# Attention's front: two stores and four loads of k issued from ScalarE's queue, and 24 constant loads issued after the second span's maxima

## What was changed

K0's two stores of its hi part are issued by ScalarE right after it wrote them, and group 0's four main k loads by ScalarE after its read of v's second half. SyncE no longer waits for k's stores before group 0's rest stores. The constants' 24 loads move from before the q and k stores to behind `max_rows(1)`.

```diff
+        def queue_k_main(queue, g):
+            for at, cols in ((0, KEYS[0]), (MAIN, KEYS[1])):
+                queue_rows(queue, k[:, g, :, cols], at, 1, K_MAIN, g, cols, main_loaded[g])
...
-            const.load(sp, w, const_loaded)
...
                 for n, slot in ((nq, 0), (nk, 0), (nk, 2), (nq, 1), (nk, 1)):
-                    store_part(n, slot, main_stored[n])
+                    if f > 0 or (n, slot) not in ((nk, 0), (nk, 2)):
+                        store_part(n, slot, main_stored[n])
                 if f > 0:
                     max_rows(0)
                 sp.wait_ge(main_stored[nq], 32)
                 load_q_main(both[0])
-                sp.wait_ge(main_stored[nk], 48)
-                load_k_main(both[0])
+                if f > 0:
+                    sp.wait_ge(main_stored[nk], 48)
+                    load_k_main(both[0])
                 for n, slot in ((nq, 3), (nq, 2), (nk, 3)):
                     store_part(n, slot, rest_stored[n])
                 load_q_main(both[1])
+                sp.wait_ge(main_stored[nk], 48)
                 load_k_main(both[1])
...
             max_rows(1)
+            const.load(sp, w, const_loaded)
             for j in range(SPANS):
                 if 0 < j < SPANS - 1:
                     max_rows(j + 1)
...
-                    read(job, parts[:, QK.index(job), 0, :], ps[PAIR_OF[job]][:, :])
+                    n = QK.index(job)
+                    read(job, parts[:, n, 0, :], ps[PAIR_OF[job]][:, :])
+                    if job == K0:
+
+                        act.wait_ge(act_read, K0 + 1)
+                        for slot in (0, 2):
+                            nc.scalar.dma_start(qk_parts[1, 0:NH // 2, slot, :, :], parts[:, n, 0, :])\
+                                .then_inc(main_stored[n], 16)
...
+            act.wait_ge(k_edges_loaded, 16 * 2)
+            act.wait_ge(main_stored[QK.index(K0)], 48)
+            queue_k_main(nc.scalar, 0)
```

More of the change, by code:

```diff
@@ L285, in attention, with queue_rows @@
         half_of, group_of = (lambda j: j // NG), (lambda j: j % NG)
+        def queue_rows(queue, tile, at, which, runs, g, cols, loaded):
+            for first, count in runs:
+                queue.dma_start(tile[at:at + count * HD, :, :],
+                                qk_parts[which, g * GH:(g + 1) * GH, first:first + count, :, cols]
+                                .rearrange("h a d t -> (a d) h t")).then_inc(loaded, 16)
+                at += count * HD
+        def queue_k_main(queue, g):
+            for at, cols in ((0, KEYS[0]), (MAIN, KEYS[1])):
+                queue_rows(queue, k[:, g, :, cols], at, 1, K_MAIN, g, cols, main_loaded[g])
         @block.sync
@@ L313, in load_rows @@
             def load_rows(tile, at, which, runs, g, cols, loaded):
[L315 to L319, removed]
+                queue_rows(sp, tile, at, which, runs, g, cols, loaded)
             def load_k_main(g):
-                for at, cols in ((0, KEYS[0]), (MAIN, KEYS[1])):
-                    load_rows(k[:, g, :, cols], at, 1, K_MAIN, g, cols, main_loaded[g])
+                queue_k_main(sp, g)
             def load_k_rest(g):
```

## What the kernel has to compute

```python
def _L0_attn_a_ref(x, wq, wk_a, wk_b, wv_a, wv_b, wo):      # DIM 256, NH 16 heads, HD 16
    q = (x @ wq.T).reshape(b, s, NH, HD).transpose(0, 2, 1, 3)
    k = (x @ wk_a.T @ wk_b.T).reshape(b, s, NH, HD).transpose(0, 2, 1, 3)
    v = (x @ wv_a.T @ wv_b.T).reshape(b, s, NH, HD).transpose(0, 2, 1, 3)
    q = _apply_decoupled_rope(q, cosf, sinf, DROPE)
    k = _apply_decoupled_rope(k, cosf, sinf, DROPE)
    scores = jnp.einsum('bhqd,bhkd->bhqk', q, k) / np.float32(np.sqrt(HD))
    attn = jax.nn.softmax(scores, axis=-1)
    out = jnp.einsum('bhqk,bhkd->bhqd', attn, v)
    out = out.transpose(0, 2, 1, 3).reshape(b, s, NH * HD)
    return out @ wo.T
...
x = x + _L0_attn_a_ref(_layernorm(x, axis=-1), ...)     # the stage of this change
x = x + _L0_ffn_ref(_layernorm(x, axis=-1), ...)
x = x + _L0_attn_b_ref(_layernorm(x, axis=-1), ...)     # a selective scan
x = x + _L0_ffn_ref(_layernorm(x, axis=-1), ...)
```

## The kernel as it stood

| part of the span (us) | what runs there | PE busy | DMA share |
|---|---|---|---|
| 0 to 42 | norm, projections, stores and loads of the parts | 22.84 | 0.66 |
| 42 to 68 | units alone, first maxima | 13.19 | 0.58 |
| 82 to 140 | scores, exponentials, units | 56.35 of 58 | 0.28 |

### Profiler output for the unedited kernel

One profiled execution on the slowest core, in us unless ns is written; L12 is line 12 of the kernel. 1 busy time (PEld: TensorE's weight loads), 2 busy tenths in 40 slices (PEclk: granted clock), 3 DMA queues, 4 the chain that ended last, 5 costly groups with the idle time before them and its releaser, 6 DMA issues. The chain is left out here.

```text
span 580.5 us, 7030 instructions; the slowest of 8 cores (570.3 to 580.5 us)
## 1 busy us (share of the span) xinstructions
PE 472.0 (81%) x2254; PEld 203.4 (35%) x2268; DVE 441.1 (76%) x529; ACT 374.7 (65%) x746; POOL 238.1 (41%) x231
## 2 busy tenths in 40 slices
PE   2935699999999999879877568788877889795696
PEld 2420022222222222164453334444433455352453
DVE  4639878988989872384465579858999999999553
ACT  1320177778778789604237499959999998884042
POOL 3140100003103000014011567768998999997240
PEclk9985589999999999875766667676888969999769
DMA  8568383031130000000006604423340340000002
GB/s 185 138 182 203 99 213 75 17 73 39 41 74 5 21 19 17 6 0 0 0 1 111 145 2 90 90 6 89 74 91 19 72 91 1 1 2 0 1 0 72
DMA packets 31337, 34.33 MB, mean 59 GB/s; under 512 B 8068, under 2 KB 21621, under 8 KB 31301
## 3 DMA queue, kind: packets, MB, share of 16 engines
q1 hardware_dynamic: 31301, 33.89, 25.9%
HBM read 23.96 MB, written 7.50 MB: 54 GB/s over the span
## 5 line engine op out<-in xcount | busy, mean ns | idle before, releaser
L603 ACT ACTIVATE attn_probs<-attn_p 128x512 f32<-128x512 f32 x256 | 132.5, 624 | 66.4 <-PE attn_p L693 52.2
L517 DVE TENSOR_REDUCE attn_maxima<-attn_p 128x1 f32<-128x1024 f32 x128 | 150.0, 1217 | 26.5 <-PE attn_p L681 24.4
L1125 POOL TENSOR_TENSOR scan_hc<-scan_h,scan_cq 128x512 f32<-128x512 f32 x96 | 121.1, 1273 | 26.0 <-DVE scan_h L1196 19.6
L1505 PE MATMUL scan_in<-const_ident,scan_inT 128*128 128x128 f32 x512 | 92.4, 319 | 44.1 <-DVE scan_h L1196 34.6
L1353 ACT ACTIVATE scan_decay<-scan_dtq,const_a 128x512 f32<-128x512 f32 x128 | 92.0, 719 | 22.2 <-DVE scan_h L1196 14.3
L1505 PEld LDWEIGHTS scan_in<-const_ident,scan_inT 128*128 128x128 f32 x512 | 66.7, 161 | 107.6 <-DVE scan_h L1196 67.9
L1196 DVE TENSOR_TENSOR_SCAN scan_h<-scan_decay,scan_in 128x512 f32<-128x512 f32 x64 | 75.4, 1206 | 6.1 <-PE scan_in L1505 5.6
L1196 DVE TENSOR_TENSOR_SCAN scan_h<-scan_decay,scan_carry,scan_in 128x512 f32<-128x512 f32 x64 | 78.0, 1267 | 0.0
L679 PE MATMUL attn_p<-attn_k,attn_q_lo 64*128 64x512 bf16 x128 | 54.9, 431 | 22.5 <-DVE attn_maxima L517 11.1
L1117 POOL TENSOR_TENSOR scan_inT<-scan_dtxT,scan_bT 128x1024 f32<-128x1024 f32 (+1 forms) x38 | 60.4, 1590 | 25.5 <-ACT scan_dtxT L1331 24.9
L707 PE MATMUL attn_p<-attn_probs,attn_v 128*32 128x512 f32 x512 | 69.0, 611 | 0.9 <-ACT attn_probs L603 0.8
(11 more groups left out here) (187 smaller groups left out, 596.7 us busy)
## 6 DMA issues: line engine op xcount, KB each, us to landing
scan_dtq<-dt_rows SPq DMA_DIRECT2D x32, 256.0 KB, 5.9
qk_parts<-attn_parts SPq DMA_DIRECT2D x16, 256.0 KB
attn_q_lo<-qk_parts SPq DMA_DIRECT2D x24, 128.0 KB, 3.2
attn_q_hi<-qk_parts SPq DMA_DIRECT2D x24, 128.0 KB, 4.0
attn_k<-qk_parts SPq DMA_DIRECT2D x24, 128.0 KB, 6.5
dt_rows<-scan_dt SPq DMA_DIRECT2D x8, 256.0 KB, 2.7
scan_cq<-c_rows SPq DMA_DIRECT2D x8, 256.0 KB, 9.8
const_x<-x SPq DMA_DIRECT2D x2, 512.0 KB, 6.4
```

What stands on the lines that cost most here:

```text
L517: nc.vector.tensor_reduce(maxima[i][:, c:c + 1], psM[m % 2][:, :], AX.X, ALU.max, negate=True)\
L603: nc.scalar.activation(probs[s % 2][:, h, :], psT[BANK[GH * s + h]], ACT.Exp, scale=SCALE)\
L1125: nc.gpsimd.tensor_tensor(hc[n % NHC][:, :], h[:, n % NH, :], cq[:, quad_of(n), span_of(chunk_of(n))], ALU.mult).then_inc(pool_weighed, 1)
L1505: tr = nc.tensor.transpose(bank(psI, n % NI)[:, t * P:(t + 1) * P], inT[:, m % 2, t, member, :, :].rearrange("p s c -> p (s c)"), const.id ...
```

## On the chip

New time over old: 1.0138, so slower.

With the change the kernel took 589.69 us (median; before: 583.45), a ratio of 1.0138 with a 95% interval of 1.0105 to 1.0171: 6.2 us slower by the medians, 8 us by the ratio.

What follows compares the result with a forecast made beforehand. The prediction took TensorE's wait for group 0's k loads to bound the front and span 2's late maxima to add a stall: 1.9 us lost less 1.3 won, 0.6 us slower, so 584.1 us, between 581.0 and 587.2.

Steps and rivals of the forecast that it cites:

- a stall of TensorE ahead of span 2's scores: Span 2: late constants delay its maxima, landing at 117.8 us against first scores at 115.96; 1.9 us lost.
- a small gain at the front: Group 0's k loads: issued from ScalarE at 34.5 us against 36.03; at most 1.5 us won, counted as 1.3.
- the direction: Whole kernel: 0.6 us slower; chance 0.43 for slower by over 0.2%, 0.24 within 0.2%, 0.33 faster.
- The first: Front: ScalarE reaches the k loads when its last read of v ends, at 34.5 us; at most 1.5 us won.
- The second, and larger: Front: rest stores issued just ahead of the k loads share the DMA engines, so 1.3 us won, not 1.5.
- its case of issues as long as at the start of the kernel: Constants behind span 1's maxima: issues take 18.2 us again instead of 14.5, with up to 5.6 us lost.

## Looking back

### Why the prediction was wrong

The forecast was 584.1 us, within 581.0 to 587.2, as a stall of TensorE ahead of span 2's scores (1.9 us lost) less a small gain at the front (1.3 us). The kernel took 589.69 us: the direction held, the size did not, and one of the two terms had the wrong sign.

**The front was to gain 1.3 us and lost about 6. This is the main cause of the longer time: group 0's k loads, issued from ScalarE's queue, now ran beside the rest stores and group 1's loads.** TensorE's first unit (the first scores for the row maxima) waits for group 0's four k loads and started at 48.9 us instead of 42.6 (medians of the cores). Two steps of the forecast failed.

The first took for granted that k's stores would have landed when ScalarE got to the k loads, so that only its last read of v counted. On core 6 that read ended at 34.39 us, but the stores had landed only at 37.3 (in the kernel before at 35.5, though the first of them had gone out 0.3 us later there), and the loads went out 1.4 us later than before instead of 1.5 us earlier (medians of the cores: 38.3 against 36.1 us).

The second, and larger, took the three rest stores (the last parts of the first two groups) beside the k loads as worth 0.2 us: a gain of 1.5 at most was booked as 1.3. With the loads that SyncE issued behind them they were worth 4 to 5.5 us. In the old order SyncE issued these stores behind the k loads, and on core 6 only 62 of their 384 packets had begun by 42 us, when the last k load was about to land (42.3 us). In the new one the stores, of 256 KB each, went out 0.9 us ahead of the k loads, group 1's loads 1.2 us behind, on the other queue, and the 512 packets of the k loads were spread over 9 us. From issue to the first unit it took 10.6 us (median) instead of 6.5. On core 6 the fourth k load was issued 2.9 us after the first instead of 1.4, and landed 7.5 us after its issue instead of 4.9. With only the rest stores and group 1's loads held until group 0's had landed, the k loads, from the same queue and issued as late, took 5.1 us, and the first unit was back at 42.9 us (48.9 with the change, 42.6 before). That run held stores and loads together, so their shares are not separated; from 38 to 47 us core 6 had begun 381 packets of 2 KB of the stores beside 511 of 1 KB of other loads. With the constants put back to their early place, so that only the transfers of the front were changed, the kernel was still 0.43% slower (0.15 to 0.71%) with a first unit at 46.1 us; with the whole change but no stall at span 2 it was 0.99% slower (0.55 to 1.43%) with a first unit at 49.9 us. Nothing later makes this up: the units that run alone, the first maxima and the first score follow the first unit at the old distance (25.5 us after, 26.0 before).

The Trainium skill says in "DMA: Bandwidth & Descriptors", section "Queues, rings and completion order", that each DMA engine takes its work in turn from the queues that have some. By that rule a transfer put on a second queue shares with what the first holds, behind it as well as ahead; the trace agrees: at 39 to 44 us core 6 began 51 to 91 packets of the k loads in each microsecond beside 50 to 74 of the rest stores, and up to 301 of the k loads when they had the engines to themselves.

**The stall was seen, and mis-sized.** The 24 loads of constants moved behind span 1's maxima, and so ahead of span 2's in SyncE's order, did hold these back as forecast. Their issues took 13.8 to 16.3 us (forecast 14.5), span 0's loads and moves 8.9 on core 6 (7.8), and the first maxima store to the loads of the maxima 3.0 (3.1, where the row of the kernel before has 3.6). Counted from the first unit, span 2's first score came 4.0 us later than before (median; 1.9 on core 6), against 1.9 in the forecast. Even its case of issues as long as at the start of the kernel (18.2 us) came to no more than 587.8 us (5.6 lost less 1.3 won), so their length is not what failed. TensorE's idle time was 2.8 to 5.1 us on the six cores of full clock. What was missing is the clock. Around that idle time TensorE was granted its lower level, 1.2 GHz of 2.4, for 3.4 or 6.8 us. Core 0, with the change:

```profile
119.00:124.00 5.00, 2.20 (x14) 0.37 (x12) 3.16 (x3) 1.67 (x3) 0.00 (x0) 0.94 0.13 25
124.00:130.00 6.00, 4.95 (x17) 0.77 (x18) 2.45 (x2) 2.17 (x4) 0.00 (x0) 0.50 0.01 2
130.00:136.00 6.00, 6.00 (x34) 1.34 (x34) 4.57 (x4) 4.66 (x10) 0.00 (x0) 0.98 0.67 151
```

Span 2 itself lasted 24.8 us for that instead of 22.6 (medians, from its first score to span 3's), and from span 3 on the scores took the same 92.4 us in every kernel. Delay and low clock together made up most of the 6.9 us by which the scores grew (169.5 against 162.6), and the four kernels with the constants in one block there all show 169 to 170 us, the four without it 163.

**Not in the forecast: the slowest core's clock hides part of the loss.** The first two losses add to 12.7 us, the time grew by 6 to 8. The difference lies in the stretch behind the attention, 76.2 us instead of 83.0 at a granted clock of 0.86 instead of 0.77 (core 0). In the profile of the kernel before, six cores were granted no more than 0.8125 from 252 to 255 us on and took 82.6 to 85.4 us over that stretch; cores 2 and 3 were granted up to the full clock and took 75.0 and 78.9, and their whole spans are 570.3 and 571.1 us, where the changed kernel's core spans at a mean clock of 0.865 or more have a median of 584.2 us. So at like clock the change costs some 13 us, what the first two losses add to. Another chip says the same: 571.7 us with the kernel before, 577.8 with the change but the constants issued six at a time, and 584.7 with the whole change (medians of core spans at 0.865 or more). A third chip gives less: 574.3 us before, 577.9 with the constants alone moved, though the scores were 7 us longer, and the kernel's time only 0.27% longer (from 0.09% shorter to 0.63% longer). Whether the stall itself brings the better clock behind it is not shown: kernels without the stall had the short stretch as well (76 to 78 us).

**Open:** with the constants late and k's hi stores on ScalarE, k's stores landed at 37.7 to 38.2 us (medians) in four kernels; with the constants early at 35.9 and 36.4; with only the constants late at 36.2; in the kernel before at 35.6. I did not find out what slows them by these 2 us.

### What to carry to other kernels

When a transfer on the critical path moves to a second queue, list what the first queue will now issue before and during it: a wait in one queue's order also kept later bulk transfers out of the way, and a wait for the critical load's landing, ahead of them, brings that back. A block of loads "for later" in a queue of program order costs its whole issue time (24 small loads: 14 to 16 us) to the next urgent transfer behind it, so it has to be cut to fit the slack of each round. And price an idle stretch of a busy TensorE with the slow microseconds behind it, here about half as much again (2.2 us beside 4.0).

### What the runs showed of the hardware

- Issuing took longer with other transfers in the way, on one queue or two. Four k loads took 1.91 us to issue from ScalarE while SyncE issued nothing, and 4.34 us while SyncE was issuing too. Two q loads of SyncE took 0.83 us alone, 1.81 us right behind the three rest stores with ScalarE silent (the kernel before), and 3.05 us with ScalarE issuing as well. The Trainium skill states in "DMA: Bandwidth & Descriptors", section "Issuing engines are not separate DMA queues", that starting transfers from several engines at once saves only the time to initiate them. Here it saved 0.7 us of that time: the k loads, the rest stores and the four q loads behind them took 7.4 us to issue from one queue and 6.7 us from two (core 6).
- Idle times of 2.8 and 2.9 us before span 2 came with 3.4 us at the lower clock level (cores 6 and 2), 3.0 to 5.1 us with 6.8 us (cores 7, 0, 1 and 3). The drop began between 2.7 us before TensorE resumed and 1.7 us after. With the rest stores held, core 6 stood idle for 2.4 us and its clock did not fall; its span 2 lasted 22.6 us, as in the kernel before.
- Behind the attention some cores were granted 0.8125 where others had the full 2.4 GHz, in the same execution: six of eight with the kernel before, four with the constants in parts, none with the change. On core 0 that made 83 us at a mean clock of 0.77 of what was 76 to 77 us at 0.86, with the same instructions.
